# A nine-layer graph attention network: the first two groups of a layer take fifteen source tiles instead of twenty, their rows are made in the layer that ends, and the steps of a row stand further apart

## The chip, the cores and the metric

The kernel runs on one core of a Trainium2 chip. The metric is device time in microseconds (us); lower is better. The engines are PE (TensorE), DVE (VectorE), ACT (ScalarE), POOL (GpSimd) and SP (SyncE, which only issues transfers here).

## The reference

3125 nodes with 128 features pass through three dense layers, nine graph attention layers and three dense layers again. `src` and `dst` hold 53,125 edges, loops included. One attention layer is:

```python
h = x @ W
al_s = h @ a_src
al_d = h @ a_dst
e = jax.nn.leaky_relu(al_s[src] + al_d[dst], 0.2)
m = jax.ops.segment_max(e, dst, num_segments=n)
ex = jnp.exp(e - m[dst])
denom = jax.ops.segment_sum(ex, dst, num_segments=n)
alpha = ex / (denom[dst] + 1e-16)
out = jax.ops.segment_sum(alpha[:, None] * h[src], dst, num_segments=n)
return out + b
```

`relu` follows each attention layer. The end of the network is a sigmoid, and its input `x` is added to it.

## The kernel before

**Dense form.** The edges are first turned into a table `counts` of 3125 by 3125 signed bytes: how often source node s is joined to destination node d. After that, each attention layer works on all pairs, not on lists. Nodes stand in 25 tiles of 125 (`LANES`), and five tiles make a chunk (625 nodes, `WIDE`). A layer has 125 slots (`SLOTS`); a slot is one source tile of 125 nodes against one destination chunk of 625 nodes. Slots are numbered through the whole network by `n`, and `divmod(n, 125)` gives the layer and the slot in it.

**A slot.** Four instructions form its chain, in four engines. ACT writes `relu` of the destination row plus the source value into PSUM (`bend`, L2140). PE adds the linear part less the row's peak (`subtract_peak`, two matmuls, L1957). DVE caps it at zero and adds the counts (`mask`, L1822). ACT takes the exponential of two slots at once (`exp`, L2147). Four slots later (`LAG`) PE multiplies the result with the source tile's features, five matmuls that are summed in PSUM (`add_tiles`, L1976). The slots go in pairs: of a pair, PE does the first slot's `subtract_peak`, one matmul of `add_tiles`, the second slot's `subtract_peak`, and then the other nine matmuls. A short step that is put on a slot stands right behind that slot's `subtract_peak`. There are two PSUM buffers for `bend`, so the `bend` of slot n waits for the `mask` of slot n-2. As 125 is odd, a slot of an even layer that is the first of its pair is the second of its pair in an odd layer.

**Groups.** Slots of one destination chunk form groups, `GROUPS`. Chunks 0 and 1 are parted in two: the first groups 0 and 1 take source tiles 0 to 19 (`EARLY` = 20), slots 0 to 19 and 20 to 39, and groups 2 and 3 take tiles 20 to 24, slots 40 to 49. Groups 4 to 6 are the chunks 2 to 4 whole, slots 50 to 124. So a layer may begin before the last source chunk of the layer ahead of it is finished. At the end of a group ACT copies the sums out of PSUM (`hold_sums`, L2164).

**A row.** Each group needs a row of destination values. DVE takes maxima over source tiles into `largest` (`take_max`, L1798: one source tile by 625 or 1250 destination nodes at a time; the table `MAXIMA` says on which slot, and these pieces stand behind the masks of the pair). Then, on slots of their own: PE turns `largest` (`turn_largest`, five transposes, L1927), DVE makes two columns (`columns`, L1806 to L1812), POOL parts them into bf16 pieces (`split_columns`, L1720 to L1744), PE turns them back (`turn_columns`, five matmuls, L1936), ACT copies (`copy_dst_rows`, L2114), PE spreads the row (`spread_row`, L1944), ACT copies (`copy_drop_row`, L2119). `ROW_TURNS` gives the slot of the first step for each group; `columns` is one slot later, turning back four, spreading six.

**Finishing a chunk.** DVE's reciprocals, POOL's `divide` (L1707), PE's transposes (`turn_nodes`, L1875), a dense product for the next layer (`make_hidden`, L1890), ACT's copies, POOL's `split_source_values` (L658 to L666), and PE's `turn_sources` (L1902). `FINISH_PE` and `FINISH_ACT` hold the slots of these steps for each of the five chunks.

All of these short steps use one area of PSUM, `MISC`, one after another. Each engine's order is written out by these tables, and an engine takes its instructions in that order and no other. Only semaphores hold it back.

## Time and profile before

| | us |
|---|---|
| median of 3 runs | 2423.97 (2423.67 to 2425.56) |
| the profiled execution, its own time | 2426.24 |
| its span, first to last instruction | 2424.2 |
| PE busy | 2057.1 (85%) |
| DVE busy | 1952.3 (81%) |
| ACT busy | 1896.8 (78%) |
| POOL busy | 342.1 (14%) |

The first 254 us of the span build the table and encode the nodes. Then come the nine layers, about 259, 241, 227, 241, 227, 238, 227, 237 and 238 us long, counted from 0 to 8, and 34 us at the end. A matmul's end is modelled in the trace, and matmuls overlap, so a busy PE isn't a PE at its peak. PE's clock has two levels, 2.4 and 1.2 GHz; the granted clock is shown as a share of the first (0.925 over the span). Idle time is put down to what ended it.

### The profile page before, as it was taken

Reading aid. Unit: us, or ns where it says so; the run is one execution under the profiler, and the core shown is the slowest. Engines: PE = TensorE matmul, PEld = TensorE weight load, DVE = VectorE, ACT = ScalarE, POOL = GpSimd, SP = SyncE. Lnnn points to the kernel's source line nnn. Section 1 sums busy time; section 2 is a strip of 40 time slices with the busy share of each in tenths; the row PEclk is TensorE's granted clock in tenths of the full one; section 3 lists DMA queues with packets and bytes.
Section 4 is the critical chain, followed back from the end, with each engine's and each line's share of the span. In section 5 each row is a group of like instructions: output and inputs, shape, how many; then the busy total and the mean of one; then the engine's idle time right before and its main releaser. Section 6 shows DMA issues by size and latency. Waiting matters only on the chain.

```text
span 2424.2 us, 41276 instructions
## 1 busy us (share of the span) xinstructions
PE 2057.1 (85%) x16242; PEld 1867.6 (77%) x16242; DVE 1952.3 (81%) x2505; ACT 1896.8 (78%) x2581; POOL 342.1 (14%) x711
## 2 busy tenths in 40 slices
PE   5674688898998898989889898898898989988997
PEld 3664578787887788878878887787888878877885
DVE  6798799878887888888779887896798788878542
ACT  2896467887887788878778887887788878877884
POOL 2000012111211111111111112211111112011100
PEclk8555698999999999999999999999999999999997
DMA  4000000000000000000000000000000000000000
GB/s 102 1 1 2 1 1 1 1 2 1 1 1 2 1 1 1 2 1 1 1 2 1 1 1 2 1 1 1 2 1 1 2 1 1 1 10 1 11 22 18
DMA packets 20514, 12.81 MB, mean 5 GB/s; under 512 B 4123, under 2 KB 19698, under 8 KB 20314
## 3 DMA queue, kind: packets, MB, share of 16 engines
q1 hardware_dynamic: 14308, 7.84, 1.2%
q10 hardware_dynamic: 5782, 1.87, 0.4%
q8 instruction: 130, 2.13, 0.4%
q14 instruction: 70, 0.57, 0.1%
q0 software_dynamic: 224, 0.40, 0.1%
HBM read 6.90 MB, written 3.20 MB: 4 GB/s over the span
## 4 chain that ended last, share of the span: by engine, by line
PE 37%; issue 22%; DVE 17%; ACT 7%; POOL 6%; DVEq 0%; POOLq 0%; ACTq 0%
PE psum L1976 24%; DVE ring L1822 9%; DVE largest L1798 7%; PE psum L1957 6%; ACT psum L2140 3%; PE psum L1890 2%; ACT ring L2147 2%; PE psum L1875 1%; DVE peak L1806 1%; POOL node_major L1707 1%; PE psum L1927 1%; PE psum L1936 1%; POOL dst_cols L1744 1%; POOL dst_cols L1734 1%; ACT drop_row L2119 1%
## 5 line engine op out<-in xcount | busy, mean ns | idle before, releaser
L1976 PE MATMUL psum<-hidden,ring 125*125 125x129 f32 x11250 | 1532.3, 285 | 33.2 <-ACT held_sums L2164 27.7
L1976 PEld LDWEIGHTS psum<-hidden,ring 125*125 125x125 f32 x11250 | 1377.0, 194 | 109.6 <-issue 45.5
L1822 DVE SCALAR_TENSOR_TENSOR ring<-psum,counts 125x625 f32<-125x625 f32 x1125 | 866.9, 803 | 385.4 <-PE psum L1957 380.7
L2140 ACT ACTIVATE psum<-drop_row,al_drop 125x625 f32<-125x625 f32 x1125 | 849.3, 784 | 368.3 <-DVE ring L1822 365.0
L1798 DVE SCALAR_TENSOR_TENSOR largest<-counts,al_tiny,largest 125x625 f32<-125x625 int8 (+1 forms) x752 | 870.7, 1159 | 8.6
L2147 ACT ACTIVATE ring<-ring 125x1250 f32<-125x1250 f32 x563 | 694.8, 1234 | 0.9 <-DVE ring L1822 0.8
L1957 PE MATMUL psum<-dst_rows,src_rows 125*125 125x512 bf16 x2250 | 498.4, 304 | 50.7 <-ACT psum L2140 49.0
L1957 PEld LDWEIGHTS psum<-dst_rows,src_rows 125*125 125x125 bf16 x2250 | 273.7, 139 | 72.9 <-ACT psum L2140 60.0
L429 PE MATMUL psum<-code_hot,lane_hot 128*125 128x100 bf16 x784 | 102.8, 312 | 42.6 <-DVE code_hot L373 42.6
L429 PEld LDWEIGHTS psum<-code_hot,lane_hot 128*125 128x125 bf16 x784 | 95.4, 213 | 50.1 <-DVE code_hot L373 50.0
L1707 POOL TENSOR_TENSOR node_major<-held_sums,denom 125x640 f32<-125x640 f32 x45 | 71.6, 1591 | 348.6 <-DVE denom L1835 348.6
L1927 PE MATMUL psum<-ident,largest 125*125 125x125 f32 x315 | 50.9, 294 | 67.4 <-DVE largest L1798 29.3
L1927 PEld LDWEIGHTS psum<-ident,largest 125*125 125x125 f32 x315 | 40.7, 195 | 79.7 <-DVE largest L1798 38.9
L1936 PE MATMUL psum<-ident_b,dst_cols 125*125 125x125 bf16 x315 | 33.0, 241 | 79.9 <-POOL dst_cols L1744 79.9
L1936 PEld LDWEIGHTS psum<-ident_b,dst_cols 125*125 125x125 bf16 x315 | 25.1, 148 | 93.4 <-POOL dst_cols L1744 91.6
L1734 POOL TENSOR_TENSOR dst_cols<-dst_rest,nothing 125x10 bf16<-125x10 f32 x63 | 22.7, 360 | 466.9 <-DVE dst_rest L1812 466.9
L458 ACT ACTIVATE counts<-sums 125x1600 int8<-125x1600 int16 x49 | 75.3, 1537 | 1.5
L373 DVE TENSOR_TENSOR lane_hot<-lane_numbers,lane_t 128x2000 bf16<-128x2000 bf16 x49 | 58.6, 1195 | 22.2 <-ACT code_t L447 22.0
L455 ACT ACTIVATE sums<-psum 125x1600 bf16<-125x1600 f32 x49 | 72.8, 1486 | 4.4 <-PE psum L429 4.4
L1720 POOL TENSOR_TENSOR early_rest<-dst_rest,nothing 125x10 f32<-125x10 f32 x18 | 11.3, 630 | 433.8 <-DVE dst_rest L1812 433.8
L658 POOL TENSOR_TENSOR src_cols<-al,nothing 125x5 bf16<-125x5 f32 x45 | 10.2, 226 | 397.9 <-ACT al L2095 370.6
L2114 ACT ACTIVATE dst_rows<-psum 125x625 bf16<-125x625 f32 x63 | 42.5, 675 | 27.7 <-PE psum L1936 27.7
(162 smaller groups left out, 1153.0 us busy)
## 6 DMA issues: line engine op xcount, KB each, us to landing
hidden<-in_x ACTq DMA_DIRECT2D x5, 280.0 KB
windows_d<-packed SPq DMA_DIRECT2D x1, 1400.0 KB
hidden<-in_x SPq DMA_DIRECT2D x5, 280.0 KB
out<-hidden SPq DMA_DIRECT2D x5, 280.0 KB
weights<-in_L_gnn_conv_W SPq DMA_DIRECT2D x1, 576.0 KB, 6.7
att<-in_L_gnn_conv_att_src SPq DMA_DIRECT2D x1, 576.0 KB, 7.2
att<-in_L_gnn_conv_att_dst SPq DMA_DIRECT2D x1, 576.0 KB, 7.2
layer_weights<-in_L_gnn_conv_W SPq DMA_DIRECT2D x8, 64.0 KB, 1.7
```

Of the source, the lines that this page charges most:

```text
L429: last = nc.tensor.matmul(cells(g, w), lane_hot[:, g % 2, w // LINES, :, w % LINES], code_hot[:, g % 2, w // LINES, :, w % LINES], start=T ...
L455: nc.scalar.activation(sums[:, g % 2, :, :].rearrange("p t (w i) -> p t w i", i=SPAN), group_cells(g), ACT.Copy).then_inc(group_copied, 1)
L458: nc.scalar.activation(counts[:, :, own], sums[:, g % 2, :, :].rearrange("p t d -> p (t d)").bitcast(I16).rearrange("p (t d) -> p t d", t= ...
L1707: nc.gpsimd.tensor_tensor(node_major[:, :, :], held_sums[:, g % 2, :, 0:FEAT], denom[:, :].rearrange("p (i o) -> p i o", o=1).broadcast_to ...
L1798: ins = nc.vector.scalar_tensor_tensor(out=own, in0=counts[:, t, a:b], scalar=al_s, in1=own, op0=ALU.min, op1=ALU.max)
L1822: nc.vector.scalar_tensor_tensor(out=ring[0:LANES, n % RING, :], in0=bent(n), scalar=0.0, in1=counts[:, t, chunk_columns(c)], op0=ALU.min, ...
L1927: last = nc.tensor.transpose(piece(i), largest[:, l % 2, WIDE * c + LANES * i:WIDE * c + LANES * (i + 1)], ident[0:LANES, 0:LANES])
L1936: last = nc.tensor.matmul(piece(i), dst_cols[:, i, :], ident_b[:, :], start=True, stop=True)
L1957: last = nc.tensor.matmul(bent(n)[:, a:b], src_rows[:, l % 2, t, :], dst_rows[:, G % ROWS_KEPT, a:b], start=False, stop=True, skip_group_c ...
L1976: last = nc.tensor.matmul(sums(i), ring[0:LANES, n % RING, LANES * i:LANES * (i + 1)], hidden[0:LANES, l % 2, t, :], start=first and i % 3 ...
L2140: nc.scalar.activation(bent(n), drop_row[:, G % ROWS_KEPT, :], ACT.Relu, bias=al_drop[:, l % 2, t, 0:1]).then_inc(bent_ready, 1)
L2147: nc.scalar.activation(slots, slots, ACT.Exp, scale=LN2).then_inc(exp_ready, len(pair))
```

## The change

`EARLY` falls from 20 to 15. Groups 0 and 1 now take the source tiles of three chunks, slots 0 to 14 and 15 to 29, and groups 2 and 3 take ten tiles each, slots 30 to 39 and 40 to 49. The row of group 1 is made before the layer begins, as that of group 0 was already: its turn is on slot 122 of the layer that ends, where it was on slot 0. For groups 0, 1, 2, 5 and 6 a row now turns back five slots after it is turned, and for groups 3 and 4 six slots after; it is spread two slots later. It was four and six. In `ROW_TURNS` numbers now count from the start of the layer ahead, so (145, 150, 152) is slots 20, 25 and 27. The source chunks 0 and 2 are finished two slots earlier and two later, and the last step of chunk 3 and the whole of chunk 4 move behind group 1's row. `MAXIMA` orders DVE's pieces anew; their number and sizes are the same (85 in a layer, 45 of 625 and 40 of 1250 columns; 100 in layer 0). Ahead of layer 0 DVE takes 15 pieces, makes the columns, and takes 6 more, where it took 20 and made the columns.

```diff
--- before
+++ after
@@ gpsimd
                 split_columns(0, 0)
+                split_columns(0, 1)
                 for l in range(LAYERS):
                     last_layer = l == LAYERS - 1
-                    split_columns(l, 1)
                     if l:
                         divide(l - 1, CHUNKS - 1)
...
                     if not last_layer:
                         split_columns(l + 1, 0)
+                        split_columns(l + 1, 1)
@@ vector
                 for m, (slot, t, a, b) in enumerate(maxima_of(0)):
-                    if slot < 0:
+                    if slot == -2:
                         take_max(0, m)
                 columns(0, 0)
+                for m, (slot, t, a, b) in enumerate(maxima_of(0)):
+                    if slot == -1:
+                        take_max(0, m)
...
-                    for g in range(len(GROUPS)):
-                        if slot == row_turn(l, g) + 1 and (g or l + 1 < LAYERS):
-                            columns(l if g else l + 1, g)
+                    for k, g, (turn, turn_back, spread_at) in turned_at(n):
+                        if n == turn + 1:
+                            columns(k, g)
@@ tensor, turn_largest
-                    if l == 0 and g < 2:
+                    if l == 0 and g == 0:
                         pe.wait_ge(src_rows_ready, CHUNKS)
                     elif g == 0:
                         pe.wait_ge(hidden_ready, chunk_number(l, 3) + 1)
-                    elif g == 1:
-                        pe.wait_ge(src_rows_ready, chunk_number(l, 3) + 1)
@@ tensor, add_tiles
                         if first and t == 0:
-                            pe.wait_ge(hidden_ready, CHUNKS * (l + 1) - 1)
+                            pe.wait_ge(hidden_ready, CHUNKS * l + EARLY // PER)
@@ tensor, free_for_nodes
-                    elif c == 3:
-                        pe.wait_ge(src_rows_ready, chunk_number(l + 1, 2) + 1)
+                    elif c > 2:
+                        pe.wait_ge(src_rows_ready, chunk_number(l + 1, c - 1) + 1)
                     else:
-                        pe.wait_ge(drop_ready, (group_number(l, 4), group_number(l, 5), group_number(l, 6), 0, group_number(l + 1, 1))[c] + 1)
+                        pe.wait_ge(drop_ready, group_number(l, 4 + c) + 1)
@@ tensor, finish_next
                     if c == 3:
 
-                        pe.wait_ge(drop_ready, group_number(l + 1, 0) + 1)
+                        pe.wait_ge(drop_ready, group_number(l + 1, 1) + 1)
                     turn_sources(f)
@@ tensor, main loop
-                            if slot == turned:
+                            if n == turn:
                                 turn_largest(k, g)
-                            if slot == turned + 4:
+                            if n == turn_back:
                                 turn_columns(k, g)
-                            if slot == turned + 6:
+                            if n == spread_at:
                                 spread_row(k, g)
@@ tables
-EARLY = TILES - PER
+EARLY = TILES - 2 * PER
...
-ROW_TURNS = (114, 0, 17, 24, 38, 64, 81)
-FINISH_PE = ((55, 57, 57, 57, 58, 58, 62), (72, 74, 74, 74, 75, 75, 79), (88, 90, 90, 90, 91, 91, 95),
-             (107, 109, 109, 109, 110, 110, 122), (7, 9, 9, 9, 10, 10, 15))
+ROW_TURNS = ((113, 118, 120), (122, 127, 129), (145, 150, 152), (153, 159, 161), (163, 169, 171), (187, 192, 194), (206, 211, 213))
+FIRST_TURNS = ((), (5, 9, 11)) + tuple(tuple(at - SLOTS for at in row) for row in ROW_TURNS[2:])
+FINISH_PE = ((53, 55, 55, 55, 56, 56, 60), (72, 74, 74, 74, 75, 75, 79), (90, 92, 92, 92, 93, 93, 97),
+             (107, 109, 109, 109, 110, 110, 131), (133, 135, 135, 135, 136, 136, 141))
...
-RECIPROCALS = (51, 56, 80, 105, 5)
+RECIPROCALS = (48, 56, 80, 105, 130)
...
-          + spaced(across(3, 0, ONE), 111 - SLOTS, 114 - SLOTS) + spaced(across(3, ONE, TWO), 116 - SLOTS, 0)
-          + spaced(across(1, THREE, ALL), 0, 11)
+          + spaced(across(0, THREE, ALL)[2:5] + across(1, THREE, ALL)[0:2], 107 - SLOTS, 117 - SLOTS)
+          + spaced(across(3, 0, ONE), 117 - SLOTS, 122 - SLOTS) + spaced(across(3, TWO, THREE), 122 - SLOTS, 4)
...
+def turned_at(n):
+
+    l = n // SLOTS
+    return [(k, g, row_turn(k, g)) for k in (l, l + 1) for g in range(len(GROUPS)) if k < LAYERS and row_turn(k, g)]
```

Three places show how instructions move.

The first is DVE at the beginning of layer 0. `largest` is what the maxima go to, `peak` and `dst_rest` are the columns of group 0, and `ring` is a mask. Before:

```order
L1794 TENSOR_SCALAR largest<-counts,al_tiny 125x625
L1798 SCALAR_TENSOR_TENSOR largest<-counts,al_tiny,largest 125x625 x19
L1806 TENSOR_REDUCE peak<-psum 125x5
L1811 TENSOR_SCALAR dst_rest<-peak 125x5
L1812 SCALAR_TENSOR_TENSOR dst_rest<-peak,al_drop 125x5
L1822 SCALAR_TENSOR_TENSOR ring<-psum,counts 125x625 x2
```

DVE there in the change:

```order
L1795 TENSOR_SCALAR largest<-counts,al_tiny 125x625
L1799 SCALAR_TENSOR_TENSOR largest<-counts,al_tiny,largest 125x625 x14
L1807 TENSOR_REDUCE peak<-psum 125x5
L1812 TENSOR_SCALAR dst_rest<-peak 125x5
L1813 SCALAR_TENSOR_TENSOR dst_rest<-peak,al_drop 125x5
L1795 TENSOR_SCALAR largest<-counts,al_tiny 125x625
L1799 SCALAR_TENSOR_TENSOR largest<-counts,al_tiny,largest 125x625 x5
L1823 SCALAR_TENSOR_TENSOR ring<-psum,counts 125x625 x2
```

Five pieces no longer stand ahead of the first columns, and six stand between the columns and the first mask, where none stood.

The second place is PE at the end of layer 3, slots 120 to 122, from the spreading of the next layer's group 0 onward. Before:

```order
L1944 MATMUL psum<-dst_rows,spread_drop 125x512
L1944 MATMUL psum<-dst_rows,spread_drop 125x113
L1976 MATMUL psum<-hidden,ring 125x129 x9
L1957 MATMUL psum<-dst_rows,src_rows 125x512
L1957 MATMUL psum<-dst_rows,src_rows 125x113
L1976 MATMUL psum<-hidden,ring 125x129
L1957 MATMUL psum<-dst_rows,src_rows 125x512
L1957 MATMUL psum<-dst_rows,src_rows 125x113
L1902 MATMUL psum<-ident_b,src_cols 125x125 x5
```

PE there in the change:

```order
L1946 MATMUL psum<-dst_rows,spread_drop 125x512
L1946 MATMUL psum<-dst_rows,spread_drop 125x113
L1978 MATMUL psum<-hidden,ring 125x129 x9
L1959 MATMUL psum<-dst_rows,src_rows 125x512
L1959 MATMUL psum<-dst_rows,src_rows 125x113
L1978 MATMUL psum<-hidden,ring 125x129
L1959 MATMUL psum<-dst_rows,src_rows 125x512
L1959 MATMUL psum<-dst_rows,src_rows 125x113
L1929 MATMUL psum<-ident,largest 125x125 x5
```

Where source chunk 3 was turned, the maxima of group 1 are turned now; chunk 3 follows nine slots later.

The third place is DVE around group 1's columns, between layers 3 and 4. Before (slots 1 and 3 of layer 4):

```order
L1822 SCALAR_TENSOR_TENSOR ring<-psum,counts 125x625 x2
L1798 SCALAR_TENSOR_TENSOR largest<-counts,al_tiny,largest 125x1250
L1806 TENSOR_REDUCE peak<-psum 125x5
L1811 TENSOR_SCALAR dst_rest<-peak 125x5
L1812 SCALAR_TENSOR_TENSOR dst_rest<-peak,al_drop 125x5
L1822 SCALAR_TENSOR_TENSOR ring<-psum,counts 125x625 x2
L1798 SCALAR_TENSOR_TENSOR largest<-counts,al_tiny,largest 125x1250
```

In the change (slots 121 to 124 of layer 3):

```order
L1823 SCALAR_TENSOR_TENSOR ring<-psum,counts 125x625 x2
L1799 SCALAR_TENSOR_TENSOR largest<-counts,al_tiny,largest 125x625 x2
L1823 SCALAR_TENSOR_TENSOR ring<-psum,counts 125x625 x2
L1799 SCALAR_TENSOR_TENSOR largest<-counts,al_tiny,largest 125x625
L1807 TENSOR_REDUCE peak<-psum 125x5
L1812 TENSOR_SCALAR dst_rest<-peak 125x5
L1813 SCALAR_TENSOR_TENSOR dst_rest<-peak,al_drop 125x5
L1799 SCALAR_TENSOR_TENSOR largest<-counts,al_tiny,largest 125x625
```

The columns moved from the layer that begins into the layer that ends, and narrow pieces stand around them instead of wide ones.

## Rows read from the trace of the kernel before

**Rows 1.** The page, busy time, share of the span, and instructions.

```profile
PE 2057.1 (85%) x16242; PEld 1867.6 (77%) x16242; DVE 1952.3 (81%) x2505; ACT 1896.8 (78%) x2581; POOL 342.1 (14%) x711
```

**Rows 2.** Windows, layers 2, 3, 5: stretch, length, busy times (instructions), clock, DMA share, GB/s.

```profile
754.00:981.00 227.00, 204.02 (x1682) 188.23 (x1681) 194.93 (x242) 188.93 (x270) 35.16 (x75) 0.98 0.01 2
981.00:1222.00 241.00, 211.48 (x1693) 194.15 (x1692) 195.16 (x242) 191.10 (x272) 38.37 (x75) 0.96 0.01 1
...
1449.00:1687.00 238.00, 208.14 (x1697) 190.98 (x1696) 195.06 (x243) 191.29 (x272) 38.35 (x75) 0.98 0.01 1
```

**Rows 3.** Timeline, PE in layer 2: two pairs of slots with no short step.

```profile
937.22 0.43 PE L1957 MATMUL psum<-dst_rows,src_rows 125*125 125x512 bf16 x2
...
940.08 0.43 PE L1957 MATMUL psum<-dst_rows,src_rows 125*125 125x512 bf16 x2
```

**Rows 4.** Timeline, layer 2, slots 17 to 21: start, duration, what, [idle before, releaser].

```profile
792.96 0.86 DVE L1798 SCALAR_TENSOR_TENSOR largest<-counts,al_tiny,largest 125x625 f32<-125x625 int8 x1
793.11 0.80 POOL L1744 TENSOR_TENSOR dst_cols<-dst_rest,nothing 125x10 bf16<-125x10 f32 x1
793.96 0.50 PE L1936 MATMUL psum<-ident_b,dst_cols 125*125 125x125 bf16 x5 [3.14 <-POOL dst_cols L1744]
794.30 3.72 PE L1976 MATMUL psum<-hidden,ring 125*125 125x129 f32 x18
...
798.54 1.52 DVE L1822 SCALAR_TENSOR_TENSOR ring<-psum,counts 125x625 f32<-125x625 f32 x2 [4.72 <-PE psum L1957]
```

**Rows 5.** Windows, 3.4 us of layer 3 right behind the turn on slot 114.

```profile
1200.96:1204.37 3.41, 3.41 (x18) 3.39 (x17) 0.00 (x0) 0.15 (x1) 0.00 (x0) 0.50 0.00 0
```

**Rows 6.** Waits of PE, layer 2: in total, times, longest.

```profile
PE psum L1936 <- POOL dst_cols L1744: 6.2, 3, 3.1
...
PE psum L1927 <- ACT drop_row L2119: 2.0, 1, 2.0
PE psum L1927 <- DVE largest L1798: 2.0, 2, 1.5
PE psum L1875 <- POOL node_major L1707: 1.6, 2, 1.0
...
PE psum L1875 <- ACT drop_row L2119: 1.1, 1, 1.1
```

**Rows 7.** Waits of PE, layer 3.

```profile
PE psum L1936 <- POOL dst_cols L1744: 11.3, 6, 3.1
PE psum L1957 <- ACT psum L2140: 4.0, 6, 1.2
PE psum L1927 <- DVE largest L1798: 4.0, 1, 4.0
...
PE psum L1875 <- POOL node_major L1707: 1.8, 2, 1.1
PE psum L1875 <- ACT drop_row L2119: 1.7, 2, 1.2
```

**Rows 8.** Windows, slots 20 to 59 and 110 to 124 of layer 2.

```profile
791.52:867.17 75.65, 66.56 (x524) 61.35 (x525) 63.68 (x78) 59.97 (x85) 14.72 (x30) 0.95 0.00 1
...
957.16:981.42 24.26, 22.74 (x197) 21.26 (x196) 20.60 (x28) 21.12 (x32) 3.52 (x11) 1.00 0.01 1
```

**Rows 9.** Windows, slots 110 to 124 of layer 3.

```profile
1189.91:1222.41 32.50, 26.44 (x211) 24.48 (x210) 20.31 (x29) 22.84 (x35) 3.41 (x11) 0.95 0.00 1
```

**Rows 10.** Groups by line and form, DVE in layers 2 and 3: busy, mean ns.

```profile
L1822 DVE SCALAR_TENSOR_TENSOR ring<-psum,counts 125x625 f32<-125x625 f32 x251 | 193.4, 803 | 76.0 <-PE psum L1957 74.8 <-issue 0.3
L1798 DVE SCALAR_TENSOR_TENSOR largest<-counts,al_tiny,largest 125x1250 f32<-125x1250 int8 x76 | 115.1, 1515 | 0.5
L1798 DVE SCALAR_TENSOR_TENSOR largest<-counts,al_tiny,largest 125x625 f32<-125x625 int8 x88 | 77.7, 884 | 1.0
```

**Rows 11.** Timeline, DVE from its first maxima to the first mask of layer 0.

```profile
227.22 17.40 DVE L1798 SCALAR_TENSOR_TENSOR largest<-counts,al_tiny,largest 125x625 f32<-125x625 int8 x19
...
246.14 0.81 DVE L1806 TENSOR_REDUCE peak<-psum 125x5 f32<-125x625 f32 x1 [1.52 <-PE psum L1927]
...
253.80 1.53 DVE L1822 SCALAR_TENSOR_TENSOR ring<-psum,counts 125x625 f32<-125x625 f32 x2 [6.58 <-PE psum L1957]
```

More of the change, by code:

```diff
@@ L1856, in _ @@
                             take_max(l + 1, m)
[L1857 to L1862 removed]
+                    for k, g, (turn, turn_back, spread_at) in turned_at(n):
+                        if n == turn + 1:
+                            columns(k, g)
+                    for k, c, at, when in finished_at(n, RECIPROCALS):
+                        if at == when:
+                            reciprocals(k, c)
                     if l == LAYERS - 1 and slot in ADD_X:
@@ L2208, in _ @@
                     for n in pair:
[L2209 to L2223 removed]
+                        for k, c, at, steps in finished_at(n, FINISH_ACT):
+                            if k == LAYERS - 1:
+                                steps = DECODER_ACT[c] if c < CHUNKS - 1 else ()
+                            if at in steps[0:1]:
+                                parts[k, c] = finish_decoder(c) if k == LAYERS - 1 else finish_next(k, c)
+                            for _ in range(steps.count(at)):
+                                next(parts[k, c])
+                        for k, g, (turn, turn_back, spread_at) in turned_at(n):
+                            if n == turn_back - 1:
                                 copy_dst_rows(k, g)
@@ L2226, in _ @@
                                     raise_shift(k, g - 2)
-                            if slot == turned + 5:
+                            if n == spread_at - 1:
                                 copy_drop_row(k, g)
@@ new lines @@
+MAXIMA_FIRST = ([(-2, *piece) for p in range(3) for piece in across(p, 0, ONE)]
+                + [(-1, *piece) for piece in across(0, ONE, TWO) + across(1, ONE, TWO)[0:1]]
+                + spaced(across(1, ONE, TWO)[1:5] + across(2, ONE, TWO), 0, 4)
+                + spaced(across(3, 0, ONE), 4, 8) + spaced(across(3, ONE, TWO), 8, 12)
+                + spaced(across(4, 0, ONE), 12, 17) + spaced(across(4, ONE, TWO), 17, 22)
+                + spaced([piece for p in range(CHUNKS) for piece in across(p, TWO, THREE)], 22, 37)
+                + spaced([piece for p in range(CHUNKS) for piece in across(p, THREE, ALL)], 37, 60))
@@ L2337, in row_turn, with finished_at @@
 def row_turn(l, g):
-    return 9 if (l, g) == (0, 1) else ROW_TURNS[g]
+    return tuple(SLOTS * (l - 1) + at for at in ROW_TURNS[g]) if l else FIRST_TURNS[g]
+def turned_at(n):
+    l = n // SLOTS
+    return [(k, g, row_turn(k, g)) for k in (l, l + 1) for g in range(len(GROUPS)) if k < LAYERS and row_turn(k, g)]
+def finished_at(n, turns):
+    l = n // SLOTS
+    return [(k, c, n - SLOTS * k, turns[c]) for k in (l - 1, l) if k >= 0 for c in range(CHUNKS)]
 def maxima_of(l):
```

66 lines of the change are left out of this document (18 added, 48 removed).

## The prediction, made before the changed kernel ran

> **What bounds the kernel now.** I read the page first for the busy shares, then the windows by layer, then the waits of PE in one even and one odd layer, and last the timeline around the longest of those waits. The page shows no engine that is full: PE 85%, DVE 81%, ACT 78% [rows 1]. Work per layer barely varies. DVE is busy 195 us in each of the layers 2, 3 and 5, yet they take 227, 241 and 238 us [rows 2]. So the time is set by a chain across engines that each take their orders in a fixed sequence, and what costs is one engine standing at the head of its queue with a step that isn't ready.
>
> What PE would need is seen where no short step stands: a pair of slots takes 940.08 - 937.22 = 2.86 us [rows 3], 1.43 us a slot or 179 us for 125. The layers take 227 and more, partly for the short steps, partly for idle PE: 227.0 - 204.0 = 23.0 us in layer 2, 241.0 - 211.5 = 29.5 us in layer 3 [rows 2].
>
> The largest part of that is one kind of wait: turning a row back (L1936) waits for POOL's columns, 6.2 us in layer 2 and 11.3 us in layer 3 [rows 6, 7]. Why it hurts beyond its length is seen at slot 21 of layer 2. PE waits 3.14 us for POOL with nine matmuls of `add_tiles` and the next `subtract_peak` queued behind; the matmuls then take 3.72 us, and DVE's next mask comes after 4.72 us of idling [rows 4]. A stretch behind another such wait, at slot 114 of layer 3, has a granted clock of 0.50, which is the lower level, 1.2 GHz; PE had just idled 4.0 us there [rows 5, 7]. So a wait of 3 us or more at this place is followed by some microseconds at half speed. PE is busy 7.5 us longer in layer 3 than in layer 2 on nearly the same matmuls [rows 2]. That is the half speed.
>
> **The change part by part.**
>
> *Work.* No matmul, piece, column or copy is added or taken away. The sum is all waiting, and clock.
>
> *The turn back.* A row's turn on PE, its columns on DVE, POOL's small operations and the turn back stood four slots apart; now it is five or six. One slot is 227/125 = 1.8 us on average [rows 2], and never less than 1.43 [rows 3]. The longest of these waits is 3.1 us, in both layers [rows 6, 7]. It falls where the turn is on the second slot of its pair: DVE makes the columns only behind the masks of the next pair, and PE reached the turn back in the middle of the pair after the turn's next. With five slots the turn back falls to the beginning of a further pair, behind nine more matmuls (2.86 less 0.5, about 2.3 us later); with six, a whole pair later (2.9). So 3.1 becomes 0 to 0.8. Where the turn is on the first slot, the waits were short already, and become shorter by the 0.5 us of one matmul and one `subtract_peak`. I leave 0.6 of 6.2 in layer 2 and 1.3 of 11.3 in layer 3: 5.6 and 10.0 us less.
>
> *The maxima for group 0.* The turn at slot 114 waited for pieces of chunk 3 that stood on slots 111 to 113: 2.0 us in layer 2 (1.5 of it there) and 4.0 in layer 3 [rows 6, 7]. The group now takes tiles up to 14, whose pieces stand on slot 99 at the latest. Less 2.0 and 4.0.
>
> *The single PSUM area.* Turning nodes waited for a drop row that was spread one slot before (1.1 and 1.7 us); chunk 2 now has two slots, chunk 1 three. Less 1.0 and 1.4. The turn of group 3 waited 2.0 us in layer 2 for a drop row that ACT copied behind a group's sums; that group now ends elsewhere, and I keep 0.7. Less 1.3. Chunk 4's nodes are turned one slot later with the same slot for the reciprocal: less 0.8 of 1.6 and 1.8 [rows 6, 7].
>
> *Sum of removed PE waits.* Layer 2: 5.6 + 2.0 + 1.0 + 1.3 + 0.8 = 10.7 us. Layer 3: 10.0 + 4.0 + 1.4 + 0.8 = 16.2 us.
>
> *Clock.* By the windows the mean clock is 0.98, 0.96 and 0.98 in layers 2, 3 and 5, so 4.5, 9.6 and 4.8 us of full-speed work were lost [rows 2]. As the waits ahead of them go, I let 3, 8 and 4 us go. Even layers: 13.7 us. Layers 1 and 3: 24.2. Layers 5 and 7: 20.2. Over layers 1 to 7: 3 x 13.7 + 2 x 24.2 + 2 x 20.2 = 130 us of PE time.
>
> *How much of it is time.* All of it, if PE were the bound everywhere; none, if DVE sets the pace. DVE needs 195 us a layer of any length [rows 2], and PE already waits 4.0 us a layer for ACT's `bend`, that is for a late mask [rows 7]. On slots 20 to 59 of layer 2 DVE is busy 63.7 of 75.7 us, and PE 66.6 [rows 8]. Neither is far from full, so a PE wait that goes lays bare part of a DVE wait. I take 0.55, a little over the middle, because PE is the fuller of the two; the ends are 0.25 and 1. That gives 0.55 x 130 = 71.5 us, with the ends 32 and 130. Layer 8 is like an even layer in its first half, with the decoder in its second, and I give it 5 (2 to 9).
>
> *DVE's load* moves over the layer's boundary. On slots 120 to 124 it had five masks and two narrow pieces, now five masks, five narrow pieces and a set of columns: at starts 0.765 us apart for masks (1.53 for two [rows 11]) and 0.9 for pieces that is 5.6 before, and 3.8 + 4.5 + 1.1 = 9.5 now. PE needs 5 x 1.43 = 7.2 us and a group's short steps. Slots 0 to 4 lose three wide pieces (1.52 us each) and the columns, and gain three narrow ones (0.88) [rows 10]: 3.0 us less. I cost it at nothing over both, since layer 3 has 32.5 us for slots 110 to 124 with DVE busy in 20.3 of them, so that 4 us more are covered [rows 9]. In layer 2 the same slots take 24.3 with 20.6 busy [rows 8]; uncovered, it would cost an even layer about 1.8.
>
> *The beginning.* DVE takes 19 pieces in 17.40 us, 0.92 each, then waits 1.52 for the turn, and waits 6.58 for the first mask [rows 11]. Five pieces fewer ahead of the columns bring everything after them 4.6 us forward. The six pieces behind the columns take 5.1 us and lie within the 6.58. In layer 0 DVE has more pieces than later, and six that stood on slots 0 to 3 are now done; five of chunk 3 come in on slots 4 to 7. Nothing is gained in work, but group 1's turn no longer waits for 20 tiles' maxima. I take 4 (0 to 8).
>
> *Total.* 71.5 + 5 + 4.6 + 4 = 85 us. Against the profiled execution's own 2426.2 us this is 2341; it stands 2.3 above the median of the runs, so 2339, rounded to **2340**. The ends: 32 + 2 + 4.6 + 0 = 39 gives 2385; 130 + 9 + 4.6 + 8 = 152 gives 2272.
>
> **The rivals.**
>
> *DVE takes over* (share 0.25 or less; 2385). For it: DVE is busy 195 us in a layer of whatever length. Against: it still idles 32 us in layer 2 and 46 in layer 3 [rows 2], 74.8 us of it ended by `subtract_peak` [rows 10].
>
> *POOL's chain grows as the room grows* (2385 too, by another way). At slot 20 a POOL operation took 0.80 us and ended 0.09 after the DVE piece that ran beside it [rows 4]. The row of group 0 now stands on slots 113 to 118 beside pieces of 1250 columns, 1.52 us each, where pieces of 0.88 stood [rows 10]. If several of a row's small operations wait for a piece each, the extra slot is eaten, and of the sum only the maxima, the PSUM area and their clock are left: 3 x 6.6 + 4 x 10.2 = 61, by 0.55 = 33, and 8 at the beginning: 2426 - 41 - 2 = 2383. The Trainium skill, "SBUF — State Buffer", § Who interferes with whom, says that a VectorE instruction with two inputs in SBUF and a GpSimd instruction that reads SBUF exclude each other for the whole of an instruction. The row agrees. It speaks against the change for group 0 and for it elsewhere, where masks, whose one input lies in PSUM, stand between; by it a collision costs at most one piece.
>
> *Slower: DVE's pile at the layer's end.* If the 9.5 us on slots 120 to 124 come late, PE stands at the head of its queue at the boundary in every layer as it does now at slot 114 of layer 3. That is worth the difference of the two layers there, 32.5 - 24.3 = 8.2 us [rows 8, 9]. Four even layers get it new: 33 us. It decides only if the share of the other 130 us that comes back is under 0.15; with 0.05 it gives 2426 - 4.6 - 7 + 33 - 2 = 2445. For it: three engines' steps crowd in one PSUM area there (seven from slot 113 to slot 8). Against: slots 0 to 4 are lighter by 3.0.
>
> *Nothing moves* (2424). The waits that go are all taken up by DVE. The Trainium skill, "Perfetto Trace Analysis", § Identifying the Most-Contended Engine, advises to work on the engine with the highest occupancy first, and this change takes work from none; the longer odd layers with equal DVE work [rows 2] show that time is to be had here without it.
>
> **How the numbers follow.** Forecast 0.54, DVE takes over 0.22, POOL's chain 0.08, slower 0.11, nothing 0.05. So faster 0.84, same 0.05, slower 0.11, where same is within 0.2% (4.8 us), about what a measurement of this kernel can tell. The range is 2295 to 2400: it leaves out the slower case, no change, and a small tail of the return near 1.
>
> **What the profile after would show.** Waits of L1936's successor for `dst_cols` near 2 us in a layer; none of the turn of `largest` for DVE in layers 1 to 8; even and odd layers closer, both about 220; clock 0.99 in layers 1 to 7; the first mask 4.6 us sooner. The prediction is wrong if DVE's idle time per layer does not fall, or if new PE waits of 2 us or more stand on slots 120 to 8.

## The result, and the profile after

The changed kernel takes 2342.65 us (median of 4 runs, 2342.16 to 2344.43) against 2424.18 (4 runs), a ratio of 0.9664 with a 95% interval of 0.9647 to 0.9681. The forecast was 2340.

The page of the changed kernel, busy time, and the rows of its fifth part that answer to PE's waits (busy, mean ns | idle before, releaser). L1978 is the changed kernel's `add_tiles`, L1959 its `subtract_peak`, L1823 its mask:

```profile
PE 2040.5 (87%) x16242; PEld 1841.8 (79%) x16242; DVE 1966.8 (84%) x2505; ACT 1893.8 (81%) x2581; POOL 370.2 (16%) x711
...
L1978 PE MATMUL psum<-hidden,ring 125*125 125x129 f32 x11250 | 1506.2, 281 | 43.8 <-ACT held_sums L2159 32.0
...
L1823 DVE SCALAR_TENSOR_TENSOR ring<-psum,counts 125x625 f32<-125x625 f32 x1125 | 870.1, 804 | 289.8 <-PE psum L1959 285.3
```

The same number of instructions on every engine, and nearly the same busy time [rows 1]. DVE's idle time ahead of its masks fell from 385.4 to 289.8 us. The waits of PE over the whole run, first of the kernel before and then of the changed one (in total, times, longest):

```profile
PE psum L1936 <- POOL dst_cols L1744: 79.9, 40, 3.2
PE psum L1957 <- ACT psum L2140: 49.0, 60, 4.0
...
PE psum L1927 <- DVE largest L1798: 29.3, 14, 5.0
PE psum L1976 <- ACT held_sums L2164: 27.7, 34, 2.0
```

```profile
PE psum L1959 <- ACT psum L2135: 69.2, 90, 4.3
...
PE psum L1978 <- ACT held_sums L2159: 32.0, 34, 2.0
PE psum L1946 <- ACT dst_rows L2109: 19.6, 30, 1.3
...
PE psum L1938 <- POOL dst_cols L1744: 13.1, 14, 5.3
```

The wait of the turn back for POOL's columns fell from 79.9 to 13.1 us, and 5.3 of that is the one ahead of layer 0. Another 2.2 is at slot 9 of layer 0, where group 1's row still turns back four slots after its turn (`FIRST_TURNS`). Two waits grew: `subtract_peak` for ACT's `bend`, that is for a late mask, 49.0 to 69.2, and the spreading (L1946) for ACT's copy of the row: 19.6, where it was 2.6 in all. The windows of layers 2, 3 and 5 answer to [rows 2]:

```profile
731.55:956.39 224.84, 204.45 (x1681) 187.78 (x1680) 197.07 (x242) 187.87 (x268) 39.45 (x78) 0.98 0.01 1
956.39:1180.77 224.38, 206.80 (x1693) 187.92 (x1692) 196.49 (x243) 191.21 (x271) 39.46 (x74) 0.99 0.01 2
1405.26:1629.18 223.92, 205.36 (x1693) 186.61 (x1692) 196.40 (x243) 191.11 (x271) 39.46 (x74) 1.00 0.01 2
```

Even and odd layers now take nearly the same time. The next table gives the time from first mask to first mask, in us, with all the experiments. Its columns are the layers 0 to 8, "first" is the start of the first mask, and "half" is time at 1.2 GHz in layers 1 to 8. Each row is one profiled execution:

```
              first     0      1      2      3      4      5      6      7      8    half
before       253.80  259.7  241.2  226.7  241.0  227.0  237.6  226.9  237.2  238.3   85.3
change       251.73  256.7  223.1  224.8  224.4  224.5  223.9  224.9  223.5  230.0   34.1
near         252.08  259.9  232.3  227.6  234.5  227.1  237.2  227.1  237.0  231.7   95.6
far          253.74  260.3  233.9  226.6  233.9  224.9  232.6  226.8  234.3  234.3   54.6
own layer    251.93  255.6  223.2  223.5  223.4  223.6  224.2  223.6  223.6  231.9   20.5
start wait   249.18  258.5  223.1  224.5  223.4  224.1  223.9  223.0  223.5  229.6   27.3
start none   248.91  263.5  223.1  224.0  223.4  223.0  223.9  224.0  223.5  233.3   34.1
light before 254.69  241.6  228.0  218.8  228.1  217.3  228.9  217.3  229.6  232.0   68.3
light after  250.93  235.1  214.0  211.4  214.2  211.4  214.7  211.4  214.4  224.6    6.8
thin         251.45  252.8  224.9  221.2  225.1  221.6  226.0  222.1  225.4  229.6   44.4
three edits  249.34  250.8  225.4  220.8  225.9  220.8  225.5  221.8  224.3  232.7   37.5
thin b       249.24  255.6  225.1  222.8  224.6  221.8  225.6  221.8  225.4  231.1   34.1
five         252.05  258.4  223.1  227.3  225.0  227.7  223.9  227.1  223.5  233.7   41.0
```

So of 81.9 us of span, the odd layers 1 to 7 gave 62.1, the layers 2, 4, 6 gave 6.4, layer 8 gave 8.3, layer 0 gave 3.0, and the beginning 2.1.

The column "half" needs a caution. Nine other executions of the kernel before had a mean granted clock between 0.925 and 0.931. By that difference, some 29 us more or less of the span are at half clock. Their times lie within 2422.66 and 2425.62 us, and the execution in the table has 0.925. So a difference of ten or twenty us in that column can be chance, and what it is worth in time isn't shown.

### The profile page after: what moved, and what is told of

Same layout as the page of the kernel before. It is cut to its first block, busy times and chain, and to the rows that moved or that the text cites. A ratio compares the mean times of both kernels' runs of the same rounds, so it can differ in the third digit from the quotient of the medians.

```text
span 2342.3 us, 41276 instructions
## 1 busy us (share of the span) xinstructions
PE 2040.5 (87%) x16242; PEld 1841.8 (79%) x16242; DVE 1966.8 (84%) x2505; ACT 1893.8 (81%) x2581; POOL 370.2 (16%) x711
## 4 chain that ended last, share of the span: by engine, by line
PE 32%; issue 27%; DVE 12%; ACT 11%; POOL 7%; POOLq 0%; DVEq 0%; ACTq 0%
PE psum L1978 20%; DVE ring L1823 6%; PE psum L1959 5%; ACT psum L2135 5%; DVE largest L1799 4%; ACT ring L2142 4%; POOL node_major L1707 2%; PE psum L1929 2%; PE psum L1894 2%; DVE peak L1807 1%; POOL held_sums L1700 1%; ACT dst_rows L2109 1%; PE psum L1879 1%; POOL early_sums L1691 1%; POOL src_rest L664 1%
## 5 line engine op out<-in xcount | busy, mean ns | idle before, releaser
L1978 PE MATMUL psum<-hidden,ring 125*125 125x129 f32 x11250 | 1506.2, 281 | 43.8 <-ACT held_sums L2159 32.0
L1978 PEld LDWEIGHTS psum<-hidden,ring 125*125 125x125 f32 x11250 | 1351.1, 191 | 121.3 <-issue 57.2
L1823 DVE SCALAR_TENSOR_TENSOR ring<-psum,counts 125x625 f32<-125x625 f32 x1125 | 870.1, 804 | 289.8 <-PE psum L1959 285.3
L1799 DVE SCALAR_TENSOR_TENSOR largest<-counts,al_tiny,largest 125x625 f32<-125x625 int8 (+1 forms) x752 | 881.6, 1174 | 7.9
L1959 PE MATMUL psum<-dst_rows,src_rows 125*125 125x512 bf16 x2250 | 500.3, 304 | 71.0 <-ACT psum L2135 69.2
L1959 PEld LDWEIGHTS psum<-dst_rows,src_rows 125*125 125x125 bf16 x2250 | 268.2, 138 | 103.1 <-ACT psum L2135 77.4
L1734 POOL TENSOR_TENSOR dst_cols<-dst_rest,nothing 125x10 bf16<-125x10 f32 x63 | 19.6, 310 | 367.0 <-DVE dst_rest L1813 367.0
L658 POOL TENSOR_TENSOR src_cols<-al,nothing 125x5 bf16<-125x5 f32 x45 | 10.2, 226 | 413.6 <-ACT al L2090 386.3
L1894 PE MATMUL psum<-layer_weights,feat_major 128*125 128x130 f32 x400 | 62.6, 287 | 9.7 <-ACT feat_major L2072 9.7
L1894 PEld LDWEIGHTS psum<-layer_weights,feat_major 128*125 128x125 f32 x400 | 50.4, 188 | 18.8 <-ACT feat_major L2072 13.6
```

Source lines behind the costliest of these rows:

```text
L1799: ins = nc.vector.scalar_tensor_tensor(out=own, in0=counts[:, t, a:b], scalar=al_s, in1=own, op0=ALU.min, op1=ALU.max)
L1823: nc.vector.scalar_tensor_tensor(out=ring[0:LANES, n % RING, :], in0=bent(n), scalar=0.0, in1=counts[:, t, chunk_columns(c)], op0=ALU.min, ...
L1894: last = nc.tensor.matmul(psum[0:LANES, MISC + i // 3, at:at + FEAT + 2], feat_major[:, LANES * i:LANES * (i + 1)], weights[:, :], start=T ...
L1959: last = nc.tensor.matmul(bent(n)[:, a:b], src_rows[:, l % 2, t, :], dst_rows[:, G % ROWS_KEPT, a:b], start=False, stop=True, skip_group_c ...
L1978: last = nc.tensor.matmul(sums(i), ring[0:LANES, n % RING, LANES * i:LANES * (i + 1)], hidden[0:LANES, l % 2, t, :], start=first and i % 3 ...
```

## Experiments

Each ratio is to the kernel before, run on the same chip, with its 95% interval.

**The distances undone (near).**

```diff
-ROW_TURNS = ((113, 118, 120), (122, 127, 129), (145, 150, 152), (153, 159, 161), (163, 169, 171), (187, 192, 194), (206, 211, 213))
+ROW_TURNS = ((113, 117, 119), (122, 126, 128), (145, 149, 151), (153, 157, 159), (163, 167, 169), (187, 191, 193), (206, 210, 212))
```

> The changed kernel with only the distances undone: every row turns back four slots after its turn and is spread six after it, at the turns of the change. Theory 1, that the distances are most of the gain, because a late turn back is what drives PE to half speed: PE's waits for the columns come back to 60 us or more over the run (79.9 before), half clock returns in the layers 1 to 8, and the time is 2385 to 2400 us. Rival, that the new groups and the row made early are most of it: waits for the columns stay under 30 us and the time is 2345 to 2360.

Measured: 2402.59 us, ratio 0.9907 (0.9892 to 0.9923). That is 2.6 us above theory 1's range and far from the rival's: one slot less in each row, two in groups 3 and 4, costs 60 us. The wait is larger than before the change (79.9 us), and so is the time at half clock (95.6 against 85.3):

```profile
PE psum L1938 <- POOL dst_cols L1744: 98.3, 49, 5.3
PE psum L1959 <- ACT psum L2135: 60.5, 66, 4.3
```

**The distances alone (far).** On the kernel before:

```diff
-ROW_TURNS = (114, 0, 17, 24, 38, 64, 81)
+ROW_TURNS = (114, 0, 17, 25, 38, 64, 81)
+TURN_BACK = (5, 4, 5, 6, 6, 5, 5)
...
-                            if slot == turned + 4:
+                            if slot == turned + TURN_BACK[g]:
```

> The kernel before with only the distances of the change: groups 0, 2, 5, 6 turn back five slots after the turn and groups 3 and 4 six after, spread two later; group 1 stays at four and six (chunk 4 needs the area on slot 7), group 3's turn moves from 24 to 25 and chunk 2 by two slots, since they would else stand ahead of the spreading they wait for. Theory 1: waits for the columns fall from 79.9 us to about 25, the odd layers come down to about 230, the even ones to about 224, and the time is about 2375. The rival: the chain is late for other reasons at the boundary, and the time is 2405 to 2424.

Measured: 2399.37 us, ratio 0.9900 (0.9885 to 0.9915). The waits for the columns fell as expected, to 21.7 us, but the time fell by 24 us and not by 50, between theory 1 and the rival. Group 1's row keeps its four slots here. What stayed is in its waits:

```profile
PE psum L1957 <- ACT psum L2140: 69.1, 86, 4.0
...
PE psum L1927 <- DVE largest L1798: 27.4, 9, 5.3
...
PE psum L1944 <- ACT dst_rows L2114: 24.1, 29, 1.3
...
PE psum L1936 <- POOL dst_cols L1744: 21.7, 19, 3.2
```

The turn at the layer's end still waits for `largest`, since group 0 still needs chunk 3. New groups and places alone gave 21.0 us (the run near), distances alone 24.2 (but for group 1), both 81.5: the two parts are worth more together than apart. Why isn't shown. In this run a stretch at half clock begins right behind the wait that is left at slot 114 in layers 1, 3, 5 and 7. So the waits that either part leaves may keep some of what the other would give.

**Group 1's row back in its own layer (own layer).**

```diff
-ROW_TURNS = ((113, 118, 120), (122, 127, 129), ...
+ROW_TURNS = ((113, 118, 120), (125, 130, 132), ...
...
-             (107, 109, 109, 109, 110, 110, 131), (133, 135, 135, 135, 136, 136, 141))
+             (107, 109, 109, 109, 110, 110, 122), (133, 135, 135, 135, 136, 136, 141))
```

> The changed kernel with group 1's row made in its own layer again: turn, turn back and spread on slots 0, 5 and 7, and source chunk 3 turned on slot 122, as before. Group 1 begins on slot 15, so the row is still there in time. Theory 1: its early place matters little by itself, since the wide distance already covers POOL; time 2340 to 2350. Rival, that making it in the layer that ends is worth something of its own (three rows of steps collide in the single PSUM area on slots 0 to 8): PE waits of 1 to 2 us per layer come back there, 8 layers, 2352 to 2365.

The waits that order the two rows and the last two chunks go back with it. Measured: 2339.08 us, ratio 0.9647 (0.9633 to 0.9662), 3.6 us under the change, with intervals that overlap, and 0.9 below theory 1's range. The rival fell. The part of the change that makes this row in the layer that ends isn't needed. In layer 2 slots 0 to 19 take 1.9 longer, slots 20 to 59 1.9 less, and slots 110 to 124 1.2 less. On slots 20 to 59 the granted clock is 0.98 where it is 0.95 in the change, and PE is busy 1.6 us less, so that gain can be the clock's alone. These are the windows, to be compared with the second fence below for the change:

```profile
730.71:765.35 34.64, 32.13 (x273) 29.68 (x272) 29.94 (x43) 31.38 (x47) 4.72 (x12) 1.00 0.01 3
765.35:838.06 72.71, 65.96 (x531) 59.85 (x529) 66.61 (x79) 60.16 (x86) 20.28 (x29) 0.98 0.01 1
930.15:954.25 24.10, 23.09 (x197) 21.31 (x196) 22.26 (x29) 20.74 (x32) 4.75 (x11) 1.00 0.00 1
```

```profile
731.55:764.32 32.77, 30.83 (x266) 28.68 (x265) 28.86 (x40) 30.96 (x47) 4.04 (x12) 1.00 0.02 4
764.32:838.97 74.65, 67.53 (x531) 61.20 (x529) 66.60 (x78) 60.12 (x86) 20.26 (x29) 0.95 0.00 1
...
894.32:931.05 36.73, 32.70 (x273) 30.08 (x271) 31.76 (x36) 31.02 (x45) 3.46 (x6) 1.00 0.00 1
931.05:956.39 25.34, 24.33 (x207) 22.66 (x206) 23.28 (x32) 20.55 (x31) 5.21 (x14) 1.00 0.01 1
```

**DVE waits for POOL ahead of layer 0 (start wait).**

```diff
                 columns(0, 0)
+                dve.wait_ge(dst_cols_ready, 1)
                 for m, (slot, t, a, b) in enumerate(maxima_of(0)):
                     if slot == -1:
```

> The changed kernel, where DVE waits for POOL's columns of group 0 before it takes the six pieces ahead of layer 0. The first mask came 2.1 us sooner than before, not 4.6. Theory 1, POOL's six small operations are held by DVE's pieces beside them (0.44 to 0.85 us each in place of 0.21 to 0.24): they take 1.6 us again, the first mask comes 2 us sooner than in the change, and the time falls by about 2 us, to 2340.5. Rival, POOL is slow there by itself, or DVE's later pieces hold up the first mask: POOL's operations stay at 0.6 to 0.85, and the time stays or rises by the 1.6 us that DVE waits.

Measured: 2341.43 us, ratio 0.9661 (0.9648 to 0.9674). The time can't be told from that of the change with these intervals; the traces can. POOL's timeline, first in the change and then here (start, duration):

```profile
242.74 0.44 POOL L1720 TENSOR_TENSOR early_rest<-dst_rest,nothing 125x10 f32<-125x10 f32 x1 [173.59 <-DVE dst_rest L1813]
243.14 0.24 POOL L1734 TENSOR_TENSOR dst_cols<-dst_rest,nothing 125x10 bf16<-125x10 f32 x1
243.46 0.64 POOL L1738 TENSOR_TENSOR dst_rest<-dst_rest,dst_cols 125x10 f32<-125x10 f32 x1
244.17 0.85 POOL L1740 TENSOR_TENSOR dst_cols<-dst_rest,nothing 125x10 bf16<-125x10 f32 x1
245.10 0.80 POOL L1742 TENSOR_TENSOR dst_rest<-dst_rest,dst_cols 125x10 f32<-125x10 f32 x1
245.98 0.85 POOL L1744 TENSOR_TENSOR dst_cols<-dst_rest,nothing 125x10 bf16<-125x10 f32 x1
```

```profile
242.55 0.21 POOL L1720 TENSOR_TENSOR early_rest<-dst_rest,nothing 125x10 f32<-125x10 f32 x1 [173.57 <-DVE dst_rest L1813]
242.72 0.24 POOL L1734 TENSOR_TENSOR dst_cols<-dst_rest,nothing 125x10 bf16<-125x10 f32 x1
243.03 0.21 POOL L1738 TENSOR_TENSOR dst_rest<-dst_rest,dst_cols 125x10 f32<-125x10 f32 x1
243.32 0.23 POOL L1740 TENSOR_TENSOR dst_cols<-dst_rest,nothing 125x10 bf16<-125x10 f32 x1
243.63 0.21 POOL L1742 TENSOR_TENSOR dst_rest<-dst_rest,dst_cols 125x10 f32<-125x10 f32 x1
243.92 0.23 POOL L1744 TENSOR_TENSOR dst_cols<-dst_rest,nothing 125x10 bf16<-125x10 f32 x1
```

With DVE's pieces beside them the six operations take 4.09 us (242.74 to 246.83), without them 1.60 (242.55 to 244.15). The first mask comes at 249.18, 2.55 sooner, a little more than the 2 us expected. Layer 0 then takes 1.8 longer, so 0.7 us of it is left at its end. Why is open: DVE has the same pieces behind the first mask in both kernels.

**The six pieces behind the first masks (start none).**

```diff
-                + [(-1, *piece) for piece in across(0, ONE, TWO) + across(1, ONE, TWO)[0:1]]
+                + [(0, *piece) for piece in across(0, ONE, TWO) + across(1, ONE, TWO)[0:1]]
```

> The changed kernel with the six pieces that stood between the first columns and the first mask put behind the masks of slots 0 and 1. DVE is idle there again while POOL makes the columns. Theory 1 (POOL is held by DVE's pieces): POOL's six operations take 1.6 us, the first mask comes at about 249.2 us, 2.5 sooner than in the change; but the 5 us of pieces now stand on slot 0 of a layer whose first 60 slots are full of DVE work, so layer 0 gets some 4 us longer, and the time is 2343 to 2345. Rival, that DVE has room in layer 0: layer 0 grows by less than 1 us and the time is 2340.

Measured: 2346.64 us (2342.88 to 2349.53), ratio 0.9681 (0.9668 to 0.9694). POOL's six operations take 1.60 us here too, and the first mask comes at 248.91. But layer 0 grows by 6.8 us, more than the 4 expected, and the time is above the 2343 to 2345 of theory 1. DVE has no room there, and the idle 6.58 us ahead of the mask are best filled, only not from their beginning.

**Less work for DVE, in the kernel before (light before) and in the changed one (light after).** Both leave out part of the maxima, so what they compute isn't the network's output.

```diff
                     before = earlier(maxima, m)
+                    b = b if before is None else a + WIDE
+                    own = largest[:, k % 2, a:b]
```

> The kernel before with part of the work left out: every piece of 1250 columns after the first of its columns covers 625 of them, so the maxima of some chunks are taken over fewer sources. DVE loses 0.63 us in some 38 pieces of a layer, 24 us in all. Theory A, that waits for rows set the pace before and DVE is behind them: a layer gets 3 to 8 us shorter, the time is 2360 to 2395. Rival, that DVE sets the pace before too: a layer gets 12 us shorter or more, and the time is under 2330.

> The changed kernel with the same part of DVE's work left out as in the run before it. Theory A, that in the changed kernel DVE has become what holds an even layer at 224.8 us (its late masks make PE wait 8.0 us in layer 2, 3.3 before): a layer gets 8 to 14 us shorter, more than the kernel before gains from the same cut, and the time is 2235 to 2280. Rival, that PE and ACT hold it: a layer gets under 5 us shorter and the time is above 2300.

Measured: 2332.36 us, ratio 0.9620 (0.9605 to 0.9635), and 2240.06 us, ratio 0.9243 (0.9228 to 0.9257). That is 92 us off the kernel before and 103 off the changed one. Layer 2 of each, in the same order:

```profile
724.24:943.07 218.83, 203.50 (x1680) 189.46 (x1679) 172.14 (x241) 188.61 (x269) 31.64 (x75) 0.98 0.01 2
```

```profile
700.04:911.47 211.43, 199.66 (x1681) 184.96 (x1680) 173.05 (x242) 186.97 (x268) 33.31 (x78) 1.00 0.01 2
```

DVE works 22.8 and 24.0 us less there (172.1 of 194.9 and 173.1 of 197.1), and the layer gets 8.2 us shorter before (227.0 to 218.8) and 13.4 in the changed kernel (224.8 to 211.4). So 56% of what is taken from DVE comes back in this even layer, against 36% before. Two things weaken the reading that DVE holds an even layer more than it did. PE's busy time fell by 4.8 us (204.5 to 199.7) with the cut in the changed kernel, where no half clock is left in layer 2, and by 0.5 (204.0 to 203.5) in the kernel before; that is most of the difference of 5.2. And in the odd layers 1 to 7 together it is the other way round: the same cut gave 42.4 us there before and 37.6 in the changed kernel.

My expectation for the kernel before was too narrow: I had it at 3 to 8 us a layer and 2360 to 2395 us, and the odd layers gave 8 to 13 and layer 0 gave 18. DVE was part of the pace before as well. The waits for late masks fell in both, from 49.0 to 12.9 us before and from 69.2 to 21.4 in the changed kernel:

```profile
PE psum L1959 <- ACT psum L2142: 12.9, 16, 4.0
```

```profile
PE psum L1961 <- ACT psum L2137: 21.4, 33, 4.3
```

**DVE's pieces more thinly on slots 94 to 109 (thin).**

```diff
-... across(0, THREE, ALL)[0:1], 59 - SLOTS, 76 - SLOTS)
+... across(0, THREE, ALL)[0:2], 59 - SLOTS, 76 - SLOTS)
-... across(0, THREE, ALL)[1:2], 76 - SLOTS, 94 - SLOTS)
+... across(0, THREE, ALL)[2:4], 76 - SLOTS, 94 - SLOTS)
-          + spaced(across(2, 0, TWO) + across(2, TWO, THREE), 94 - SLOTS, 107 - SLOTS)
+          + spaced(across(2, 0, TWO) + across(2, TWO, THREE), 94 - SLOTS, 110 - SLOTS)
-          + spaced(across(0, THREE, ALL)[2:5] + across(1, THREE, ALL)[0:2], 107 - SLOTS, 117 - SLOTS)
+          + spaced(across(0, THREE, ALL)[4:5] + across(1, THREE, ALL)[0:2], 110 - SLOTS, 117 - SLOTS)
```

> The changed kernel with DVE's pieces set out on slots 59 to 117 more nearly as before: chunk 2's ten pieces on 94 to 109 in place of 94 to 106, two of the five wide pieces that stood on 107 to 116 moved to slots 59 to 93. Slots 90 to 109 take 36.7 and 36.4 us in layers 2 and 3 of the change and took 33.0 and 33.9 before. Theory, that it is DVE's crowding there: they fall by 1.5 to 3 us in each layer and the time by 8 to 20, to 2322 to 2334. Rival, that it is chunk 2's finish, two slots later, or the moved pieces crowd elsewhere: the time stays within 5 us of 2342.

Measured: 2336.98 us, ratio 0.9639 (0.9625 to 0.9654), 5.7 us under the change and less than the theory's 8, with intervals that just overlap. Slots 90 to 109 of layer 2 take 34.1 in place of 36.7 us:

```profile
890.48:924.57 34.09, 32.61 (x272) 30.03 (x271) 29.32 (x35) 30.80 (x44) 3.47 (x6) 1.00 0.00 1
```

In layer 3 they take 36.3, nearly the 36.4 of the change. So the crowding explains most of the longer stretch in the even layer (2.6 of 3.7 us) and not in the odd one; there chunk 2's finish, or another step, is still open, and no run tries it. Odd layers got 0.7 to 2.1 us longer. In the profiles each of them has one stretch of 3.4 us at half clock, and in the change layer 3 alone has one; layer 3 is the one that lost only 0.7. That goes together, and isn't shown to be the cause.

**Three edits together (three edits), and with the wide pieces otherwise (thin b).** Own layer, thin and start wait in one kernel; the second differs by `across(0, THREE, ALL)[1:3]` on slots 76 to 93 and `[3:5]` on 110 to 118, with chunk 3's first pieces on 119 to 122. Slots 59 to 93 so hold three of these wide pieces, where thin has four and the change two.

> Three edits of the changed kernel together, each of which was measured alone: group 1's row in its own layer (2339.1), DVE's pieces on slots 59 to 117 set out more thinly (2337.0), DVE waiting for POOL's columns ahead of layer 0 (2341.4), against 2342.65 of the change. If their gains add up, the time is 2342.65 - 3.6 - 5.7 - 1.2 = 2332. If they share one wait, it stays at 2336 to 2339.

> As the run before it, with the moved wide pieces otherwise: one of them on slots 76 to 93 instead of two, and the last four of that part on 110 to 118. The thinner setting made the even layers 3 us shorter and the odd ones 1.5 longer, the latter on slots 60 to 89, where two pieces more stood. If the odd layers' loss comes from those pieces, they gain 1 us each here and the time is 2328 to 2331; if it comes from where pairs begin, nothing is gained, 2332 to 2336.

Measured: 2334.8 us (2332.06 to 2336.96), ratio 0.9635 (0.9621 to 0.9648), and 2341.46 us, ratio 0.9669 (0.9654 to 0.9684). The first is the fastest full kernel here, 7.8 us under the change. Its median lies 2.2 below that of thin alone, with intervals that overlap. It stands between the 2332 of gains that add up and the 2336 to 2339 of gains that share one wait, so it decides for neither. In thin b layer 0 lost 4.8 us against it and the even layers up to 2.0, while the odd ones moved by 1.3 at most, in both directions. Its time lies above both of the expectations. The idea that the pieces moved to slots 60 to 89 cost the odd layers 1 us each fell, as far as taking one of the two away can show.

**Five slots for groups 3 and 4 (five).**

```diff
-... (153, 159, 161), (163, 169, 171), ...
+... (153, 158, 160), (163, 168, 170), ...
```

> The changed kernel with groups 3 and 4 turning back five slots after the turn instead of six. Theory: five slots already put a whole run of nine matmuls between, so that PE's waits for the columns rise by under 8 us over the run (13.1 in the change) and the time stays within 5 us of 2342. Rival: the sixth slot is needed, as each wait is followed by half clock: waits rise to 30 us and the time to 2360.

Measured: 2357.74 us, ratio 0.9725 (0.9711 to 0.9740), 15 us over the change. The rival was right in time and near in cause: the waits for the columns rose by 9.6 us, to 22.7 and not to 30. They rose where the layers got longer. The odd layers 1, 5 and 7 stayed at 223.1, 223.9 and 223.5, with 0.7 us more of this wait each. The even ones gained 2.2 to 3.2 and layer 8 3.7, and each of them has a wait of 1.5 or 1.6 us for the columns where it had none. The spreading's wait for ACT's copy rose as well, by 6.6 us over the run. In the profiles the time at half clock rose from 34.1 to 41.0. First the whole run, then layer 2:

```profile
PE psum L1959 <- ACT psum L2135: 64.6, 86, 4.3
...
PE psum L1946 <- ACT dst_rows L2109: 26.2, 32, 1.3
PE psum L1938 <- POOL dst_cols L1744: 22.7, 19, 5.3
```

```profile
PE psum L1946 <- ACT dst_rows L2109: 3.0, 3, 1.2
PE psum L1938 <- POOL dst_cols L1744: 1.6, 1, 1.6
```

## Why the prediction was right, and where a step of it missed

**What bounds.** Right: no engine's work changed, and the time went by 82 us. That the turn back's wait for POOL was the largest part was confirmed by the run near: 60 us of 81 go when it comes back. The run far adds that taking most of this wait away isn't enough by itself, as it gives 24.

**The removed waits.** I left 0.6 and 1.3 us of the columns' wait in layers 2 and 3. Layer 3 has 1.4 and layer 2 none. The wait for `largest` at the layer's end is gone. The spreading's new wait for ACT's copy, 17 us over the run, wasn't in the sum: the distance from turning back to spreading was left at two slots. Nor had the sum any other new wait. In layer 2 PE's idle time fell only from 23.0 to 20.4 us, where I had taken 10.7 away: `subtract_peak` waits 4.7 us more for `bend`, the spreading 1.6 for the row's copy, `add_tiles` 1.3 more for ACT's copies of sums, and the dense product 0.8 more for ACT's copy:

```profile
PE psum L1959 <- ACT psum L2135: 8.0, 10, 2.1
PE psum L1978 <- ACT held_sums L2159: 3.6, 4, 2.0
PE psum L1978 <- ACT early_sums L2159: 1.6, 2, 1.2
PE psum L1946 <- ACT dst_rows L2109: 1.6, 2, 1.0
...
PE psum L1894 <- ACT feat_major L2072: 1.3, 1, 1.3
```

**The clock.** I expected 3 us back in each even layer, 8 in layers 1 and 3 and 4 in layers 5 and 7, 33 us in all. The odd layers did about that: their time at half clock fell by 17.1, 13.7, 10.2 and 6.8 us, and half of the sum is 24, as forecast. PE's busy time fell by less, 4.7 us in layer 3 and 2.8 in layer 5. The even layers gave nothing. They are 6.8 us each at half clock before and after, and PE is busy 204.5 us in layer 2 where it was 204.0. That term failed, 9 us of the sum. I also wrote that half clock follows waits of 3 us or more. In the changed kernel it followed a wait of 1.88 us at slot 44 of layer 3. The same wait stands at slot 44 of layer 1, and the clock stayed at its full level there, as it did in layers 5 and 7. So the length of the wait doesn't decide it, and what does isn't shown. The waits in layers 1 and 3, then the 3.4 us from 1.3 us behind the start of each matmul:

```profile
587.83 1.34 PE L1978 MATMUL psum<-hidden,ring 125*125 125x129 f32 x10 [1.88 <-ACT held_sums L2159]
...
1036.04 1.33 PE L1978 MATMUL psum<-hidden,ring 125*125 125x129 f32 x10 [1.88 <-ACT held_sums L2159]
```

```profile
589.13:592.54 3.41, 2.96 (x25) 2.50 (x24) 2.95 (x3) 3.41 (x5) 0.88 (x1) 1.00 0.01 2
1037.34:1040.75 3.41, 3.41 (x16) 2.79 (x15) 2.58 (x3) 2.96 (x5) 0.89 (x1) 0.50 0.01 2
```

**The share that becomes time.** Its sum was near, 68.5 us for layers 1 to 7 where I had 71.5, and its parts weren't: that it came so close is luck. One share of 0.55 for all layers failed: layers 1 and 3 gave 18.1 and 16.6 of 24.2 (0.72), layers 5 and 7 gave 13.7 of 20.2 (0.68), and the even layers gave 1.9, 2.5 and 2.0 of 13.7 (0.16), under the 0.25 of the rival in which DVE takes over. In the even layers that rival came true in part. Layer 2's waits for ACT's `bend`, that is for late masks, went from 3.3 to 8.0 us, and they are 4.7 of the 8.4 us of new waits above; the others are for ACT's copies. The light runs show that DVE's work holds an even layer now, and not clearly that it holds it more than before. The odd layers gave more than forecast and the even ones less, and the two misses cancelled.

**Layers 8 and 0.** Layer 8 gave 8.3 us where I had 5, and layer 0 gave 3.0 where I had 4, both within their ends.

**The beginning.** I gave 4.6 us and it was 2.1. The failed step is "The six pieces behind the columns take 5.1 us and lie within the 6.58". They do, but POOL works in that gap too, and DVE's pieces held its operations: 4.09 us in place of 1.60. I had weighed that very rule for the rows of later layers and not for this place, where pieces stand back to back with no mask between. The Trainium skill, "SBUF — State Buffer", § Who interferes with whom, has it that a VectorE instruction with two SBUF inputs and a GpSimd instruction that reads SBUF shut each other out for a whole instruction; the trace agrees for the last three of POOL's operations, which lasted 0.80 to 0.85 us beside pieces of 0.88 where they take 0.21 to 0.23 alone. The run start wait shows that DVE's pieces are the cause, as the first mask came 2.55 us sooner with DVE held back.

**DVE's load over the boundary.** Costed at nothing, it was 1.1 us in layer 2 (24.26 to 25.34, slots 110 to 124), under the 1.8 that I gave as uncovered, and the rival of a pile there did not come. What I didn't see is slots 90 to 109: 33.0 to 36.7 us in layer 2, 33.9 to 36.4 in layer 3. I had compared DVE's load only on slots 120 to 4; thin shows it for layer 2.

**The rival of no change** speaks of the most occupied engine. It fell, as 82 us went with no work taken away from any. The light runs show that work taken from DVE gives about as much again: 23 or 24 us less a layer gave 92 us in the kernel before and 103 in the changed one.

**What the row's early place gave.** I had no term of its own for it. Own layer shows that it isn't needed: without it the median is 3.6 us lower.

**What the profile after would show.** DVE's idle time per layer fell (30.4 to 26.1 us in layer 2, 44.5 to 26.2 in layer 3), and no wait of 2 us or more stands on slots 120 to 8 of the layers 1 to 7. The layers take 223 to 225 us and not about 220. The first mask came 2.1 us sooner and not 4.6.

## What to carry to other kernels

Where engines take orders written out by hand and none is full, find the step at the head of a queue that isn't ready, and give its chain more room, so that a run of other work falls between; then look at the next step of the same chain, since the wait moves there. Take two kinds of layers apart before giving one share to both, as waits that go come back as time only where no other engine is next. And when idle time of one engine is filled, ask who else works in it, and whether both read SBUF.
